# Projection and attention in one block: the first group's loads and maxima moved into the projection

### Which function is being tuned?

```python
def _tc_rmsnorm(x, t, gw, gb, bw, bb):
    g = (t @ gw.T + gb)[:, None, :]
    b = (t @ bw.T + bb)[:, None, :]
    inv_rms = jax.lax.rsqrt(jnp.mean(x * x, axis=-1, keepdims=True) + EPS)
    return g * x * inv_rms + b

def _attention(x, Wq, Wk, Wv, Wo):
    q = (x @ Wq.T).reshape(B, L, H, dh)
    k = (x @ Wk.T).reshape(B, L, H, dh)
    v = (x @ Wv.T).reshape(B, L, H, dh)
    attn = jnp.einsum('blhd,bmhd->bhlm', q, k) / scale
    p = jax.nn.softmax(attn, axis=-1)
    return jnp.einsum('bhlm,bmhd->blhd', p, v).reshape(B, L, D) @ Wo.T

x0 = x
x = x + _attention(_tc_rmsnorm(x, t, g1w, g1b, b1w, b1b), Wq, Wk, Wv, Wo)
x = x + _swiglu(_tc_rmsnorm(x, t, g2w, g2b, b2w, b2b), gate_w, hid_w, out_w)
return x0 + x
```

### What was edited?

The two blocks become one, `project_attend`. The sync queue stores the first four chunks (all of batch 0), waits until they are stored, loads k, q and v of batch 0's first group, and only then goes on with the stores of chunk 4. In the last projected chunk (chunk 7) TensorE puts a pair of score matmuls of attention's chunk 0 after each of the first three quarters of a tile, and VectorE reduces three pairs and then evicts the tile before. The projection's tiles use four banks there instead of six; the other four hold the scores. SBUF is shared anew: the first k, q and v buffers lie beside the projection's buffers (over the raw weights), the second ones over them. The row of ones of the second k buffer is copied by a DMA instead of a memset. Copies of code that stay the same are left out.

```diff
-def project(nc, xT, cT, wT, modT, mod_bias, ones_in, qk_scr, v_scr, mod):
+def project_attend(nc, xT, cT, wT, modT, mod_bias, ones_in, ident_in, qk_scr, v_scr, o_scr, mod):
...
+    LAST_BANKS = 4
+    AHEAD = 3
...
+        with ExitStack() as early:
+            w_raw = Rig(nc, early, "p0").sb("w_raw", [P, 3, KT, D])
+        kbuf = [rig.sb("kbuf0", [AUG, HG, L], F32R)]
+        qbuf = [rig.sb(f"qbuf{i}", [AUG, HG, CH], F32R) for i in range(3)]
+        vbuf = [rig.sb("vbuf0", [P, MT, P])]
...
+        prob = rig.sb("prob", [P, TILES, HG, CH])
+        pair_sum = rig.sb("pair_sum", [P, 2, HG, CH])
+        total = rig.sb("total", [P, 2, 2, HG, CH])
+        kbuf.append(rig.sb("kbuf1", [AUG, HG, L], F32R))
+        qbuf.append(rig.sb("qbuf3", [AUG, HG, CH], F32R))
+        vbuf.append(rig.sb("vbuf1", [P, MT, P]))
...
             @block.sync
...
-                with sp.Fori(0, CHUNKS) as c:
-                    for k in range(TILES):
-                        sp.wait_ge(tile_free, c * TILES + BANKS + k + 1)
+                def store(c):
+                    for k in range(QKV):
+                        sp.wait_ge(tile_free, c * QKV + BANKS + k + 1)
...
+                def all_stored(c):
+                    for s in range(SLOTS):
+                        sp.wait_ge(qk_stored[s], 32 * (QK // SLOTS) * (c + 1) + 32)
+                    for s in range(VSLOTS):
+                        sp.wait_ge(v_stored[s], 16 * (QKV - QK) // VSLOTS * (c + 1) + 16)
...
+                for c in range(CPB):
+                    store(c)
+                all_stored(CPB - 1)
+                sp.wait_ge(weights_split, 3)
+                load_k(0, 0)
+                load_q(0)
+                for h in range(1, HG):
+                    load_k(0, h)
+                load_q(1)
+                load_q(2)
+                sp.dma_start(ident[:, :], ident_in[:, :]).then_inc(consts_in, 16)
+                sp.dma_start(ones[:, :], ones_in[:, 0:DH]).then_inc(consts_in, 16)
+                for quarter in range(HG):
+                    load_v(0, quarter)
+                for c in range(CPB, CHUNKS):
+                    store(c)
+                send_rows(0, PAIRS)
+                all_stored(CHUNKS - 1)
+                sp.wait_ge(sT_ready, 1)
+                sp.dma_start(kbuf[1][ROWS:AUG, :, :].bitcast(F32), kbuf[0][ROWS:AUG, :, :].bitcast(F32)
+                             ).then_inc(k_ones[1], 16)
+                for c in range(STAGES):
+                    chunk(c)
...
             @block.vector
...
                 dve.sem_inc(smax_free, 2)
-                for x in range(PAIRS):
-                    reduce(x, x % 2, x)
-                negate(0, PAIRS - 1)
-                for x in range(2):
-                    reduce(PAIRS + x, (PAIRS + x) % 2, x)
-                copy_rows(0, PAIRS + 2, (PAIRS + 2) % 2)
+                for k in range(QKV):
+                    for x in range(AHEAD * k, min(AHEAD * (k + 1), PAIRS)):
+                        reduce(x, x % 2, x)
+                    if k == QKV - 2:
+                        negate(0, PAIRS - 1)
+                    if k == QKV - 1:
+                        copy_rows(0, PAIRS, PAIRS % 2)
+                        for x in range(2):
+                            reduce(PAIRS + 1 + x, (PAIRS + 1 + x) % 2, x)
+                    if k > 0:
+                        last_tile(k - 1)
+                last_tile(QKV - 1)
                 for x in range(2, EARLY):
                     reduce(PAIRS + 1 + x, (PAIRS + 1 + x) % 2, x)
...
             @block.tensor
...
-                pe.wait_ge(consts_in, 32)
-                for x in range(PAIRS):
-                    scores(0, x, x, x % 2)
-                for x in range(2):
-                    scores(1, x, PAIRS + x, (PAIRS + x) % 2)
-                transpose_max(0, PAIRS + 2, (PAIRS + 2) % 2)
-                for x in range(2, EARLY):
-                    scores(1, x, PAIRS + 1 + x, (PAIRS + 1 + x) % 2)
-                pe.wait_ge(k_ones, 1)
+                def last_chunk():
+                    c = CHUNKS - 1
+                    pe.wait_ge(h_ready, c + 1)
+                    pe.wait_ge(rms_ready, c + 1)
+                    pe.wait_ge(consts_in, 32)
+                    for k in range(QKV):
+                        if k < LAST_BANKS:
+                            pe.wait_ge(tile_free, c * QKV + k + 1)
+                        else:
+                            pe.wait_ge(tile_free, c * QKV + BANKS + k - LAST_BANKS + 1)
+                        for kt in range(KT):
+                            mm = tile_part(c, 1, k, k % LAST_BANKS, kt)
+                            if kt == KT - 1:
+                                mm.then_inc(tile_ready, 1)
+                            x = AHEAD * k + kt
+                            if k == 0 and kt == 0:
+                                pe.wait_ge(tile_free, c * QKV + BANKS)
+                            if kt < AHEAD and x < PAIRS:
+                                scores(0, x, x, x % 2)
+                            elif k == QKV - 1 and kt == 0:
+                                transpose_max(0, PAIRS, PAIRS % 2)
+                            elif k == QKV - 1 and kt < 3:
+                                scores(1, kt - 1, PAIRS + kt, (PAIRS + kt) % 2)
+                    for x in range(2, EARLY):
+                        scores(1, x, PAIRS + 1 + x, (PAIRS + 1 + x) % 2)
+
+                last_chunk()
+                pe.wait_ge(k_ones[0], 1)
                 for c in range(STAGES):
                     chunk(c)
```

More of the change, by code:

```diff
@@ new lines, in project_attend @@
+    STAGES = B * GROUPS * CPB
+    MT = L // P
+    QT = CH // P
+    ROWS = 3 * DH
+    AUG = ROWS + 1
+    PAIRS = HG * QT * (L // CH) // 2
+    EARLY = 6
+    REST = PAIRS - EARLY
+    PERIODS = MT // 2
+    PER = PAIRS // PERIODS
+    EXPS = MT * HG
+    QUARTER = MT // HG
+    TILES = 4
+    DEN_PERIOD = 3
+    BEFORE = PAIRS + 1 + EARLY
+    ITEMS = PAIRS + 2
+    AHEAD = 3
+    with ExitStack() as ctx:
+        rig = Rig(nc, ctx, "p2")
+        with ExitStack() as early:
[3 more added lines that the diff above has]
+        vbuf = [rig.sb("vbuf0", [P, MT, P])]
+        part = rig.sb("part", [P, HG * QT, 2])
+        negmax = rig.sb("negmax", [P, HG * QT])
+        rows = rig.sb("rows", [HG * QT, P])
+        ones = rig.sb("ones", [P, DH])
+        ident = rig.sb("ident", [P, P])
+        with ExitStack() as early:
+            rig1 = Rig(nc, early, "p1")
+            w_part = rig1.sb("w_part", [P, 2, 3, KT, D], F32R)
+            h = rig1.sb("h", [P, 2, 2, KT, CH], F32R)
+            out_qk = rig1.sb("out_qk", [P, SLOTS, 2, CH])
+            out_v = rig1.sb("out_v", [P, VSLOTS, D])
+            xc = rig1.sb("xc", [P, 2, KT, CH])
+            sq = rig1.sb("sq", [P, KT, CH])
+            rms = rig1.sb("rms", [P, CH])
+            inv = rig1.sb("inv", [P, CH])
+            mod_w = rig1.sb("mod_w", [P, 4, D])
+            cond = rig1.sb("cond", [P, B])
+            bias = rig1.sb("bias", [P, B, 4, KT])
+            gb = rig1.sb("gb", [P, 2, KT])
+            ones_sq = rig1.sb("ones_sq", [P, P])
+            tile = rig1.ps("tile", [P, BANKS, CH])
+            ss = rig1.ps("ss", [P, CH])
+            mod_ps = rig1.ps("mod_ps", [P, B, 4, KT])
+        prob = rig.sb("prob", [P, TILES, HG, CH])
[4 more added lines that the diff above has]
+        vbuf.append(rig.sb("vbuf1", [P, MT, P]))
+        o_sb = rig.sb("o_sb", [P, 2, CH])
+        den_sb = rig.sb("den_sb", [P, CH])
+        sT = rig.ps("sT", [P, 3, CH])
+        o_ps = rig.ps("o_ps", [P, CH])
+        smax = rig.ps("smax", [P, 2, 2, CH])
+        proj_in = rig.sem("proj_in")
@@ L93, in project, with left, first_item, max_item @@
         v_stored = [rig.sem(f"v_stored{i}") for i in range(VSLOTS)]
+        consts_in = rig.sem("consts_in")
+        k_ones = [rig.sem(f"k_ones{i}") for i in range(2)]
+        k_in = [[rig.sem(f"k_in{i}{h}") for h in range(HG)] for i in range(2)]
+        v_in = [[rig.sem(f"v_in{i}{quarter}") for quarter in range(HG)] for i in range(2)]
+        q_in = [rig.sem(f"q_in{i}") for i in range(4)]
+        smax_ready = rig.sem("smax_ready")
+        smax_free = rig.sem("smax_free")
+        negmax_done = rig.sem("negmax_done")
+        rows_in = rig.sem("rows_in")
+        sT_ready = rig.sem("sT_ready")
+        exp_done = rig.sem("exp_done")
+        pv_done = rig.sem("pv_done")
+        pair_added = rig.sem("pair_added")
+        pair_settled = rig.sem("pair_settled")
+        total_in = [rig.sem(f"total_in{i}") for i in range(2)]
+        evacuated = rig.sem("evacuated")
+        inverted = rig.sem("inverted")
+        o_ready = rig.sem("o_ready")
+        o_stored = [rig.sem(f"o_stored{i}") for i in range(2)]
+        def left(c):
+            return STAGES - 1 - c
+        def first_item(c):
+            if c == 0:
+                return BEFORE
+            base = BEFORE + ITEMS - 1 + (c - 1) * ITEMS
+            return base - EARLY if left(c) == 0 else base
+        def max_item(c):
```

(256 more changed lines are left out.)

245 lines of the change are left out of this document (18 added, 227 removed).

### What does the profiler show before the change?

One profiled execution on the slowest core, in us unless ns is written; L12 is line 12 of the kernel. 1 busy time (PEld: TensorE's weight loads), 2 busy tenths in 40 slices (PEclk: granted clock), 3 DMA queues, 4 the chain that ended last, 5 costly groups with the idle time before them and its releaser, 6 DMA issues. The chain is left out here.

```text
span 3313.1 us, 38607 instructions
## 1 busy us (share of the span) xinstructions
PE 3152.1 (95%) x14960; PEld 2020.4 (61%) x14960; DVE 1991.5 (60%) x1796; ACT 1421.9 (43%) x2501; POOL 1620.2 (49%) x540
## 2 busy tenths in 40 slices
PE   5999699999999999999999997699999998999999
PEld 4777255455555555555554552478888876888887
DVE  4554678878778788787887871653333347333332
ACT  2221066666666666666666665321111124111111
POOL 2000188888888888888888887312111202212110
PEclk9999599999999999999999998799999999999999
DMA  4444468787777777877878756311000030101001
GB/s 155 176 169 161 103 130 172 155 169 164 163 166 162 166 165 160 167 162 165 170 159 166 145 121 134 134 39 39 20 19 19 32 140 19 39 20 38 19 0 51
DMA packets 120945, 376.87 MB, mean 114 GB/s; under 512 B 11328, under 2 KB 28496, under 8 KB 94048
## 3 DMA queue, kind: packets, MB, share of 16 engines
q0 software_dynamic: 30064, 210.86, 30.7%
q1 hardware_dynamic: 90736, 164.02, 17.1%
HBM read 114.53 MB, written 58.72 MB: 52 GB/s over the span
## 5 line engine op out<-in xcount | busy, mean ns | idle before, releaser
L546 DVE TENSOR_REDUCE p_part<-p_smax 128x1 f32<-128x1024 f32 x1024 | 1185.4, 1217 | 261.8 <-PE p_smax L636 256.9
L532 ACT ACTIVATE p_prob<-p_sT 128x512 f32<-128x512 f32 x2048 | 1081.3, 599 | 580.9 <-PE p_sT L623 567.7
L489 POOL TENSOR_TENSOR p_pair_sum<-p_prob 128x2048 f32<-128x2048 f32 x192 | 882.3, 4595 | 132.0 <-ACT p_prob L532 103.8
L636 PE MATMUL p_smax<-p_kbuf,p_qbuf 96*128 96x512 f32 x2048 | 740.2, 444 | 36.9 <-DMA p_ones<-in_ones 29.8
L1073 PE MATMUL p_bank<-p_h,p_w_part 128*128 128x512 f32 x3072 | 720.0, 390 | 0.0
L623 PE MATMUL p_sT<-p_qbuf,p_kbuf 97*128 97x512 f32 x2048 | 667.0, 403 | 5.0 <-ACT p_prob L532 3.6
L1073 PEld LDWEIGHTS p_bank<-p_h,p_w_part 128*128 128x128 f32 x3072 | 576.6, 188 | 125.8
L636 PEld LDWEIGHTS p_smax<-p_kbuf,p_qbuf 96*128 96x128 f32 x2048 | 331.3, 193 | 408.2 <-DVE p_part L546 281.3
L656 PE MATMUL p_o_ps<-p_prob,p_vbuf 128*32 128x512 f32 x4096 | 493.6, 600 | 0.0
L623 PEld LDWEIGHTS p_sT<-p_qbuf,p_kbuf 97*128 97x128 f32 x2048 | 385.5, 189 | 165.5 <-ACT p_prob L532 85.7
L991 DVE TENSOR_TENSOR p_act_sb<-p_bank,p_act_sb 128x512 f32<-128x512 f32 x128 | 88.5, 692 | 559.9 <-ACT p_act_sb L902 559.9
(11 more groups left out here) (77 smaller groups left out, 1469.9 us busy)
## 6 DMA issues: line engine op xcount, KB each, us to landing
p_total<-p_pair_sum POOLq DMA_DIRECT2D x192, 1024.0 KB, 7.1
qk_scr<-p_out_qk SPq DMA_DIRECT2D x128, 256.0 KB, 2.2
p_kbuf<-qk_scr SPq DMA_DIRECT2D x96, 256.0 KB, 7.7
p_qbuf<-qk_scr SPq DMA_DIRECT2D x96, 256.0 KB, 7.5
p_scratch<-in_w_blocks SPq DMA_DIRECT2D x16, 1536.0 KB, 6.1
p_xc<-in_xT POOLq DMA_DIRECT2D x8, 1024.0 KB, 9.0
v_scr<-p_out_v SPq DMA_DIRECT2D x32, 256.0 KB, 2.3
p_vbuf<-v_scr SPq DMA_DIRECT2D x32, 256.0 KB, 8.3
```

The source lines that it names most:

```text
L489: pool.tensor_tensor(out, prob[:, at, :, :], prob[:, at + 1, :, :], ALU.add).then_inc(pair_added, 1)
L532: act.activation(prob[:, i % TILES, h, :], sT[:, s_bank(n), :], ACT.Exp, scale=SCALE).then_inc(exp_done, 1)
L546: dve.tensor_reduce(part[:, k // 2, k % 2:k % 2 + 1], smax[:, slot, :, :], AX_XY, ALU.max).then_inc(smax_free, 1)
L636: mm = pe.matmul(smax[:, slot, half, :], qbuf[0:ROWS, c % 4, h, q * P:(q + 1) * P], kbuf[0:ROWS, c // CPB % 2, h, kc * CH:(kc + 1) * CH], ...
```

### What were the times without the change?

| what | value |
|---|---|
| median of 3 runs | 3319.98 us (3318.2 to 3321.37) |
| the profiled execution's own time | 3314.82 us |
| its span in the trace | 3313.1 us |
| TensorE busy | 3152.1 us, 95% of the span |
| VectorE busy | 1991.5 us, 60% |
| ScalarE busy | 1421.9 us, 43% |
| GpSimd busy | 1620.2 us, 49% |
| mean granted TensorE clock | 0.975 of full speed |

### Did it help?

The kernel now needs 1.6% less time.

The changed kernel takes 3266.44 us (median of 6 runs, 3264.04 to 3269.91) against 3319.27 us of the kernel before in the same comparison (6 runs): ratio 0.9842, 95% interval 0.9829 to 0.9854, that is 48 to 57 us less, 52.8 by the medians. The span of the profiled execution went from 3313.1 to 3265.0 us, 48.1 us less: the profiled execution of the kernel before (3314.82 us) lies 4.5 us under its median, that of the changed kernel (3266.70 us) at its median.

The account below looks back on a forecast made before the run. VectorE was taken to bound the last chunk with its maxima. About 50 us gained there, less some 14 us in chunk 4 and perhaps 1 or 2 at lower clock, gave about 36 us saved: 3284 us (3268 to 3300).

Parts of the forecast that it names:

- both mechanisms: Loads and maxima moved into the projection gain about 50 us; stores queued behind the loads give back some 14 us.
- from chunk 7's start to the first transposed scores: Last projected chunk, empty TensorE and first maxima: 111.5 us before, 61 us with the maxima inside the chunk.
- stores behind the loads, chunks 4 and 5: Chunk 4's stores wait behind 25 us of loads: some 14 us lost, perhaps 1 or 2 more at lower clock.
- attention and the last stage: The kernel after the projection and first maxima: should not move.
- the length of the last chunk: Last projected chunk with maxima inside: VectorE's 32 pairs 41 us, twelve evictions 8 us, plus start and six pairs: 61 us.
- The price of the loads: In chunk 4, TensorE runs dry at about 26 us and starts chunk 5 near 45 instead of 31.4: some 14 us.
- its slower case: Blocked stores stop chunk 4 throughout the loads, twice over through late normalization (60 us), last chunk stretched: about 3330 us; slower 0.03.

### Why was the prediction right in kind and too small?

**The main cause.** The change saves 52.8 us because the first group's loads (an empty TensorE for 29.8 us) and the first chunk's maxima (50.8 us at VectorE's pace and half of TensorE's clock) no longer follow the last projected chunk, but lie inside the projection: from the start of that chunk to the first transposed scores it takes 55.4 us instead of 114.2. With the maxima alone put back behind the chunk the kernel took 3294.44 us, with the loads put back as well 3310.74 us, with the old blocks and only the projection's buffers in new places 3314.52 us, against 3318.36 us before in the same comparison. So the maxima inside the chunk are worth 28 us, the early loads 16 us net, the one block and the new places 8 us together.

**The forecast was 3284 us (3268 to 3300), 36 us less; measured were 3266.44 us, 52.8 us less.** The direction and both mechanisms were right. Against the traces, which differ by 48.1 us, term by term:

| term | forecast, us | traces, us |
|---|---|---|
| from chunk 7's start to the first transposed scores | 111.5 to 61, -50.5 | 114.2 to 55.4, -58.8 |
| stores behind the loads, chunks 4 and 5 | +14 to 16 | +14.3 |
| the projection's other chunks | none | -5.4 |
| attention and the last stage | none | +1.8 |

Of the nearly 17 us between forecast and measurement the last chunk's length is 5.6, the stretch that it replaces 2.7, the faster projection 5.4, less 1.8 in the rest. The last 4.7 us lie in no trace: by so much the two medians differ more than the two profiled executions do.

**The step that failed: the length of the last chunk, 61 us forecast, 55.4 measured.** The forecast had VectorE set the pace there, at 1.3 us for a pair of score matmuls: the old maxima's 50.3 us over 38 pairs. That pace was read from a stretch at half of TensorE's clock and carried to one at the full clock. The timeline of VectorE in the kernel before shows what was in it: two reductions, then a wait for TensorE.

```profile
358.56 2.35 DVE L546 TENSOR_REDUCE p_part<-p_smax 128x1 f32<-128x1024 f32 x2 [30.35 <-PE p_smax L636]
361.09 2.36 DVE L546 TENSOR_REDUCE p_part<-p_smax 128x1 f32<-128x1024 f32 x2 [0.18 <-PE p_smax L636]
363.63 2.36 DVE L546 TENSOR_REDUCE p_part<-p_smax 128x1 f32<-128x1024 f32 x2 [0.18 <-PE p_smax L636]
```

Two pairs start every 2.53 us there, 1.27 us a pair. In the changed kernel TensorE keeps its clock, hands over in time, and three reductions and an eviction take 4.15 us; less the eviction's 0.69 us that is 1.15 us a pair. Over 32 pairs this is some 5 us. It is the clock and not the neighbouring tiles: behind the last tile of the changed kernel, with score matmuls alone beside them and the clock at 1.00 until 357.8 us, five reductions take 5.74 us, 1.15 each:

```profile
353.86 5.74 DVE L520 TENSOR_REDUCE p_part<-p_smax 128x1 f32<-128x1024 f32 x5
```

With the maxima put back behind the chunk, too, the first three reductions took 3.48 us, begun before the clock fell, and later two began every 2.54 us. The start took 1.7 us (302.74 us to the first reduction at 304.45) instead of about 4, which is what the forecast's 61 us leave for it after 38 pairs and twelve evictions; the end of the stretch, with the six pairs, took about 1 us more than forecast. That VectorE and TensorE are nearly even there (52.6 us busy each) was not far from the forecast's 49 and 45 us.

**A smaller slip in the same term: 111.5 us were 114.2.** The last chunk was taken to be 31.4 us long, but that was the width of a window that had been chosen, not a chunk: TensorE's timeline has its first matmul at 293.91 us, 33.6 us before the end. The stretch that the change replaces was 2.7 us longer. The 0.22 us a matmul has the same slip in it: 31.38 us divided by the 144 matmuls of a chunk, where the row counts 136; 96 of them really took 22.40 us, 0.233 each.

**The price of the loads was right, by two errors that cancel.** The forecast had ten tiles fit into slots and banks, TensorE dry 26 us after the start of chunk 4, a slot free at 32 and chunk 5 begun at 45. So it went: dry after ten tiles at 29 us, a slot at 36, chunk 5 at 44.76, with the queue issuing loads for 26 us (25 forecast). Against a true chunk of 35.1 us, not 31.4, that is a loss of 9.7 us, not 14. The missing 4.6 us came in chunk 5, where late v stores delayed a sum of squares; this the forecast had only in its slower case. So the agreement is luck in part, and the new places hide some of the price besides: with the one block and the new places but no early loads, chunks 4 to 6 took 103.2 us, in the changed kernel 119.2, 16 us more. That the price comes from giving the loads all at once ahead of the stores is shown: with the same loads dealt out one by one behind the stores the three chunks took 104.8 us.

**What was not forecast at all: a faster projection.** The forecast had no term for the new places in SBUF. There the projection's matmuls start every 226.7 instead of 229.2 to 233.3 ns. With the kernel before and nothing but its projection's buffers moved, the time was 3314.52 instead of 3318.36 us (ratio 0.9985, interval 0.9975 to 0.9995). Not all of the 5.4 us is the places. Chunk 1 starts 1.7 us earlier, but in five traces with the new places its start varies from 79.97 to 81.65 us; and TensorE waits less for the sums of squares of the next chunk (0.64 us in chunks 1 to 3, where it was 1.43, 0.75 and 0.60), the cause of which stays open.

### What carries over to other kernels?

A pace read from a stretch at a lower clock, or from one that waits on its neighbour, can be too slow for the same work elsewhere: look for the idle time between the operations before multiplying. Take the length of a stage from its first instruction to the first of the next stage, not from a window drawn by eye. When loads are moved ahead of stores in one queue, count how many tiles the buffers hold while the loads are issued, and deal the loads out between the stores instead.

### What did the runs show of the hardware that was not expected?

**Where the operands lie changes a matmul's pace.** With the same program, 128x512 matmuls of float32 parts started every 233.3 ns (q and k tiles) and 229.2 ns (v tiles: 48 of them from 282.91 to 293.91 us) with the buffers in one place, and every 226.7 ns for both in another, the granted clock being 1.00 in each. Which buffer's place matters, and why, stays open. The Trainium skill (TensorE: Matmul & The Clock Gate, Back-to-back issue gap) gives 512/2.4 + 2.5, about 216 ns, as the gap of an isolated warm matmul of 512 columns and about 131 ns for a sustained stream of weight loads and matmuls; the section names no influence of the place. No whole group of the projection's tiles came under 226.7 ns a matmul here, and the measurement decides.

**TensorE loses its clock under a stage that looks busy.** With the maxima alone behind the chunk the granted clock stood at 1.00 (2.4 GHz) through chunk 7, and at 0.50 (1.2 GHz) from 338.5 us on; between the last projected matmul and the drop TensorE was busy for 1.86 of 3.24 us, waiting for VectorE. Afterwards it shows 6.19 of 6.50 us busy, but that is the slower clock. Interleaved with the projection the same score matmuls ran at 1.00. In the changed kernel the clock fell only behind the last tile, at 357.8 us, after a stretch of score matmuls alone in which TensorE was busy for 1.47 of 3.54 us (353.86 to 357.40 us). The Trainium skill (TensorE: Matmul & The Clock Gate, Part 1: The HAM clock gate) has the same two levels, 1.2 and 2.4 GHz; the trace agrees, with 0.50 and 1.00.
